# A state-space layer on one core: three of the six carry copies per chunk move from GpSimd to ScalarE

## Chip, cores, metric

The kernel runs on one core of one Trainium2 chip, as one launch. The metric is the device time in microseconds (us), from the first to the last instruction of that core with what lies around them; 3 runs of the kernel before gave a median of 5826.39 us (5824.25 to 5832.24).

## What is computed

Eight images of 96 channels and 64 x 64 pixels go through two layers. The first is a mixture of four small experts (96 to 192 to 96 with a GELU, the best two of four by a router, added to the input). The second is a Mamba layer over the 4096 pixels of an image, once forward and once in reverse. Cut to what matters:

```python
x = x + scale * sum(gate_e * (gelu(x @ fc1_e + b1_e) @ fc2_e + b2_e))      # experts
x_in = concatenate([layernorm(x), layernorm(x)[:, ::-1]])                  # forward and reverse
xr, z = split(x_in @ W_in); xr = silu(causal_conv4(xr) + conv_b)
dt, Bm, Cm = softplus(...), ..., ...                                       # from xr @ W_xproj
def step(h, inp):                                                          # 192 x 16 states
    h = exp(dt_t[:, :, None] * A) * h + (dt_t * x_t)[:, :, None] * B_t[:, None, :]
    return h, einsum('ben,bn->be', h, C_t)
y = (ys + xr * D) * silu(z);  out = (forward + reverse) @ W_out * 0.5 + x
```

The recurrence over the 4096 pixels is the core of it: 192 x 16 = 3072 states per image and direction.

## The kernel before, in words

**Tiling.** The 3072 states are 24 tiles (`NT`) of 128 partitions, in six batches (`NB`) of four (`BATCH`). The pixels are cut into chunks of 512 (`CH`), 8 per direction and image. One chunk in one direction is a **body**; there are 8 x 16 = 128 of them, forward ones (`rev` 0) and reverse ones (`rev` 1), even and odd ones in turn (`odd`). Bodies are numbered 0 to 127 through the run, 0 to 15 in an image, of which 0 to 7 are forward. The even bodies also carry the experts' work of one more piece of the next image: adding up the experts (`Y2`, PE), its copy `copy_x2` (L1020, ScalarE), the layer norm, and the load `load_piece` of the next piece of x (`xp`), on which the first expert product (`hidden`, L708) waits.

**A tile's way.** ScalarE writes exp(dt * A) of a tile into one of three PSUM banks (`exp_dA`, L1105, `RING` = 3, two tiles ahead of the scan). VectorE scans the tile over the 512 pixels (`scan`, L1386), in place in `X`, with the last pixel of the chunk before as start value (`carry`). When the four tiles of a batch are scanned, GpSimd copies their last pixel (the first one in reverse) out of `X` into `carry` (`times_c`, L1490, 128 x 4 elements), and then overwrites the batch in place with its product with C (L1492). TensorE sums the states of the product (`sum_states`, L817), which frees the slot of `X` for another batch. The input dt * x * B of the next batches is made by GpSimd for the low two (`times_b`, L1482) and by VectorE for the high four (L1370).

**The order of the work** is written out by hand, one in-order list for each engine, joined by counting semaphores.
- VectorE, in body n: scans 0 to 23; `make_dt` (L1358) ahead of scans 4 and 6; the product of B ahead of scans 7, 11, 15 and 19; `gate_y` (L1391) ahead of scan 6 (for the y of the body before, where a reverse body is finished) and ahead of scan 13 in reverse bodies; three `gate_hidden` (L1350) ahead of scans 14, 15 and 16.
- ScalarE has one slot after each exponential. Slot i issues the exponential of tile i + 2, which waits for scan i - 1 (all of batch s when i is 4(s+1)). Behind it: slot 0 `seed_x` (L1034, even bodies) and `softplus_start` (L1075, L1077); slot 1 `copy_bc` (L1086) and L1081; slot 2 and 3 the other softplus; slot 5 `copy_b`, `evacuate` (L1115) and slot 5 or 6 `seed` (L1110); slot 6 `copy_x2` in even bodies; slots 7 to 10 the layer norm; slot 11 three GELUs with table loads on both sides (L990, L981); slots 12 and 16 `copy_b`; slot 19 the SiLUs (L1060, L1065) with table loads.
- GpSimd, in body n: `times_x` low (L1463), batch 0, `times_x` high, batches 1 and 2, `times_b` for body n + 1, `normalise` (L1455, even bodies), batch 3, `times_b`, batches 4 and 5. Batch 5 is thus done when body n + 1 has begun.
- TensorE sums batches 4 and 5 of body n - 1 in body n. In an odd body they stand behind `hidden(3)`; in an even body between three expert products and the other three (L762), which end `Y2`. Then y_begin (L811), the sum of batch 0, more expert work, the sum of batch 1, the gate rows (L753) and the projections (L783).
- SyncE issues all transfers in one queue, with waits between them. In that order: the store of `bc` (waits for `copy_bc`), the loads of B (wait until that store has landed), the store of the low dt (waits for `times_x` low), `load_piece`.

**The wait of the carry.** `times_c` waits for the fourth scan of its batch, copies, counts `s_carry` up, waits for that count (GpSimd's own copy has to be done before the product overwrites `X`), and multiplies. VectorE waits for `s_carry` at the first tile of a batch one body later.

Of the kernel before, what the change touches and what calls it, by code (L numbers as in the profile page):

```python
# [6 lines left out]
IMGS, C, PIX = 8, 96, 4096  # L7
# [3 lines left out]
CH = 512  # L11
NCH = PIX // CH
NT = DI * NST // P
# [6 lines left out]
BODIES = 2 * NCH  # L20
# [4 lines left out]
BATCH = 4  # L25
NB = NT // BATCH
# [26 lines left out]
def slot(par, s):  # L53

    return 3 + s if s < LOW else HIGH_SLOTS[par][s - LOW]
# [195 lines left out]
def moe_mamba(nc, A):  # L251
    f32, bf16 = mybir.dt.float32, mybir.dt.bfloat16
    ALU, ACT, AX = mybir.AluOpType, mybir.ActivationFunctionType, mybir.AxisListType
    ctx = ExitStack()
    with ctx:
        def sb(name, shape, dt=f32):
            return ctx.enter_context(nc.sbuf_tensor(name, shape, dt))

        def sem(name):
            return ctx.enter_context(nc.semaphore(name))  # L260
# [72 lines left out]
        X = sb("X", [P, SLOTS, BATCH, CH])  # L333
        carry = sb("carry", [P, NT])
# [59 lines left out]
        s_scan = sem("h_ready")  # L394
        s_seen = sem("batch_scanned")
        s_carry = sem("carry_ready")
        s_hc = sem("hC_ready")
        s_sum = sem("y_summed")
        s_ev = sem("y_evacuated")
# [17 lines left out]
        s_tail = sem("last_chunk")  # L417

        block = ctx.enter_context(nc.Block())

# [543 lines left out]
        def _(act):  # L966
            A_ = nc.scalar.activation
# [104 lines left out]
            def softplus_start(k, u, b):  # L1072

                act.wait_ge((s_shi, s_slo)[k], b * 32 + 32)
                A_(LOG[k], begin(u, f"D{k}")[0:ROWS_OF[k], :], ACT.Abs).then_inc(s_sp[k], 1)  # L1075
                act.wait_ge(s_sp[k], b * 3 + 1)
                A_(LOG[k], LOG[k], ACT.Exp, scale=-1.0).then_inc(s_sp[k], 1)  # L1077
# [18 lines left out]
            def exp_dA(n, i, par):  # L1096
# [7 lines left out]
                dt = lo[:, group - HIGH, :] if i < LOW * BATCH else hi[:, par, group, :]  # L1104
                A_(p_a[i % RING][:, :], dt, ACT.Exp, scale=amat[:, column(i):column(i) + 1]).then_inc(s_exp, 1)  # L1105

            def seed(n, low, par):

                act.wait_ge(s_ev, n * 2 + (2 if low else 3))
                A_(p_y[:, :], xr[low][:, par, :], ACT.Copy, scale=dvec[low][:, :]).then_inc(s_seed, 1)  # L1110
# [51 lines left out]
            def body(img, q, rev, odd, head, last, before, p0, u, even, ahead):  # L1162
                n, pc = body_number(img, q, rev, odd), piece_number(img, q, rev)
                par, nxt = odd, 1 - odd
                nrev = (rev == 1) != (last and odd == 1)
                for i in range(NT):
                    if i + LEAD < NT:
                        exp_dA(n, i + LEAD, par)
                    else:
                        exp_dA(n + 1, i + LEAD - NT, nxt)  # L1170

                    if i == 0:
                        if not odd:
                            seed_x(u, pc)
                        softplus_start(1, u, n + 1)
                    if i == 1:
                        copy_bc(u, n + 1)
                        softplus_log(1, n + 1)
                    if i == 2:
                        softplus_start(0, u, n + 1)  # L1180
                    if i == 3:
                        softplus_log(0, n + 1)
                    if i == 5:
                        copy_b(n, 0, par)
                        if before == 0:
                            evacuate(n - 1, 0, img * NCH + (NCH - 1 if rev else q * 2 + odd - 1))
                            seed(n, 1, par)
                    if i == 6 and before != 0:
                        seed(n, 1, par)
                    if i == 6:  # L1190
                        if before == 1:
                            seed_out(u, finished(img, q, rev, odd)[2])
                        if not odd:
                            copy_x2(u, pc - 1)
                    if i == 7 and not odd:
                        ln_centred(u, pc - 1)
                    if i == 8:
                        if before == 1:
                            copy_out(u)
                        copy_b(n, 1, par)  # L1200
                    if i == 9 and not odd:
                        copy_gates(u)
                    if i == 10 and not odd:
                        ln_rstd(u, pc - 1)
                    if i == 11:
                        gelu(u, range(3, 6) if odd else range(3))
                    if i == 12:
                        copy_b(n, 2, par)
                    if i == 13 and not rev:
                        evacuate(n, 1, img * NCH + q * 2 + odd)  # L1210
                        seed(n, 0, par)
                    if i == 14 and rev:
                        seed(n, 0, par)
                    if i == 16:
                        copy_b(n, 3, par)
                    if i == 19:
                        silu_x(u, par)
                        if nrev:
                            silu_z(u, nxt)
                        main_tables()  # L1220

            bodies(act, body)
            act.wait_ge(s_tail, 1)
            A_(xf[:, :], p_b[0:C, :], ACT.Copy).then_inc(s_tail, 1)

# [2 lines left out]
        def _(dve):  # L1228
# [144 lines left out]
            def scan(n, i, rev, par, head):  # L1373
                s, j = divmod(i, BATCH)
                if j == 0:
                    if s < LOW:
                        dve.wait_ge(s_bl, n * LOW + (s + 1))
                    else:
                        dve.wait_ge(s_bh, n * HIGH + (s - LOW + 2))
                    if not head:  # L1380
                        dve.wait_ge(s_carry, n * NB + (s + 2 - NB))
                dve.wait_ge(s_exp, n * NT + (i + 1))
                a, h = p_a[i % RING][:, :], X[:, slot(par, s), j, :]
                if rev:
                    a, h = a[:, ::-1], h[:, ::-1]
                V.tensor_tensor_scan(h, a, h, 0.0 if head else carry[:, i:i + 1], ALU.mult, ALU.add).then_inc(s_scan, 1)  # L1386
# [58 lines left out]
        def _(pool):  # L1445
            G = nc.gpsimd
            pool.sem_inc(s_hc, 1)
            pool.sem_inc(s_xn, 1)
            pool.sem_inc(s_carry, 1)
            G.memset(wr[:, :], 0.0).then_inc(s_wr, 1)  # L1450

            def normalise(pc):
# [32 lines left out]
            def times_c(n, s, par, rev):  # L1485
                if s == 0:
                    pool.wait_ge(s_c, n * 64 + 64)
                pool.wait_ge(s_scan, n * NT + (BATCH * (s + 1) + 8))
                pool.sem_inc(s_seen, 1)
                G.tensor_copy(carry[:, BATCH * s:BATCH * s + BATCH], X[:, slot(par, s), :, 0 if rev else CH - 1]).then_inc(s_carry, 1)  # L1490
                pool.wait_ge(s_carry, n * NB + (s + 2))
                G.tensor_tensor(batch(par, s), batch(par, s), quads(cR, par, s), ALU.mult).then_inc(s_hc, 1)  # L1492


# [78 lines left out]
```

## Time and profile before

| | |
|---|---|
| median of 3 runs | 5826.39 us (5824.25 to 5832.24) |
| the profiled execution | 5823.86 us |
| its span, first to last instruction | 5822.1 us |
| busy VectorE / GpSimd | 5275.9 us (91%) / 5157.2 us (89%) |
| busy TensorE / ScalarE | 4627.1 us (79%) / 4528.6 us (78%) |
| mean granted TensorE clock | 0.821 |
| moved by DMA | 959.63 MB, 165 GB/s |

A row of a timeline gives the start in us from the span's start, the duration in us, the engine, the line of the kernel, the operation with output and inputs, how many instructions are merged, and in brackets how long the engine was idle before it and what ended that. A row of the waits gives the waiting engine and line, what it waited for, the sum in us, how many times, and the longest. A group row gives the line, engine, operation, shapes and count, then busy us and mean ns of one, then the idle time before these instructions and what ended most of it.

### The profile page before, as it was taken

The page shows a single profiled execution, that of the slowest core. Times are in us where ns is not written, and L with a number is a line of the kernel's source. Part 1 is how long each engine was busy: PE and PEld are TensorE (multiplying, and loading weights), DVE is VectorE, ACT ScalarE, POOL GpSimd, SP SyncE. Part 2 cuts the span into 40 slices and gives each one's busy share as a digit, 9 for nine tenths or more (in the row PEclk, how much of TensorE's full clock was granted, in tenths as well). Part 3 has the DMA queues.
Part 4 walks back from the last instruction along what each step waited for, and adds up shares of the span by engine and source line. Part 5 has one row for each costly group of instructions (what it writes and reads, how often), then busy time and mean ns, then how long its engine had stood idle before and what let it go on. Part 6 is the DMA issues. An engine that isn't in the chain of part 4 may idle for free.

```text
span 5822.1 us, 66909 instructions
## 1 busy us (share of the span) xinstructions
PE 4627.1 (79%) x13259; PEld 1367.2 (23%) x13259; DVE 5275.9 (91%) x4497; ACT 4528.6 (78%) x6861; POOL 5157.2 (89%) x2128
## 2 busy tenths in 40 slices
PE   8877887778877788777887788777887778877887
PEld 3222222222222222222222222222222222222222
DVE  2499999999999999899999999999999999999998
ACT  3588778787878877787877877878777878788786
POOL 0299999999999989999999999999999999899998
PEclk8887888878887888887887888887888888888888
DMA  4377767767767677677677677677776776776776
GB/s 109 83 169 172 171 164 170 174 160 176 176 163 174 161 173 173 159 172 170 163 170 170 164 172 169 163 173 164 170 175 164 168 176 160 173 173 161 170 174 153
DMA packets 419916, 959.63 MB, mean 165 GB/s; under 512 B 56944, under 2 KB 57193, under 8 KB 384984
## 3 DMA queue, kind: packets, MB, share of 16 engines
q1 hardware_dynamic: 419544, 955.73, 69.1%
q14 instruction: 268, 2.20, 0.2%
q8 instruction: 104, 1.70, 0.1%
HBM read 771.41 MB, written 184.11 MB: 164 GB/s over the span
## 4 chain that ended last, share of the span: by engine, by line
DVE 23%; issue 21%; PE 19%; DMA 14%; ACT 12%; POOL 5%; SPq 3%; DVEq 1%; ACTq 1%; POOLq 0%
DVE X L1386 15%; DMA bc_d<-bc 6%; DVE X L1370 5%; PE ps L783 4%; ACT ps L1105 3%; POOL X L1492 3%; PE ps L762 3%; DMA xp<-in_x 3%; PE ps L708 3%; PE ps L817 2%; DVE hid L1350 2%; PE ps L788 2%; DMA lo_d<-bc 2%; SPq L541 1%; DMA lo<-lo_d 1%
## 5 line engine op out<-in xcount | busy, mean ns | idle before, releaser
L1492 POOL TENSOR_TENSOR X<-X,cR 128x2048 f32<-128x2048 f32 x768 | 3478.2, 4529 | 61.8 <-POOL carry L1490 0.2
L1386 DVE TENSOR_TENSOR_SCAN X<-ps,carry,X 128x512 f32<-128x512 f32 x2688 | 3264.8, 1262 | 156.0 <-ACT ps L1105 134.1
L1105 ACT ACTIVATE ps<-hi,amat 128x512 f32<-128x512 f32 x2048 | 1374.6, 682 | 659.0 <-DVE X L1386 655.8
L1482 POOL TENSOR_TENSOR X<-lo,bR 128x2048 f32<-128x2048 f32 x258 | 1168.0, 4527 | 36.5 <-DMA lo<-lo_d 35.5
L1370 DVE TENSOR_TENSOR X<-hi,ps 128x2048 f32<-128x2048 f32 x512 | 1159.1, 2264 | 11.2 <-PE ps L817 9.9
L817 PE MATMUL ps<-X,red 128*32 128x512 f32 x6144 | 896.2, 663 | 330.4 <-POOL X L1492 328.8
L783 PE MATMUL ps<-win,w_u 97*128 97x512 f32 (+1 forms) x2080 | 1106.3, 681 | 1.8 <-ACT xr L1060 0.9
L1105 ACT ACTIVATE ps<-lo,amat 128x512 f32<-128x512 f32 x1026 | 687.0, 677 | 132.4 <-DVE X L1386 90.7
L798 PE MATMUL ps<-xr,wd 128*96 128x512 f32 (+1 forms) x520 | 458.0, 979 | 321.9 <-ACT xr L1060 272.6
L708 PE MATMUL ps<-xp,w 96*128 96x512 f32 x768 | 493.6, 775 | 103.4 <-DMA xp<-in_x 102.0
L783 PEld LDWEIGHTS ps<-win,w_u 97*128 97x128 f32 (+1 forms) x2080 | 372.0, 189 | 658.6 <-issue 644.7
L1386 DVE TENSOR_TENSOR_SCAN X<-ps,X 128x512 f32<-128x512 f32 x384 | 445.9, 1205 | 33.7 <-ACT ps L1105 33.7
L762 PE MATMUL ps<-hid,w 128*96 128x512 f32 x852 | 440.2, 652 | 40.1 <-ACT ps L1034 29.8
L1350 DVE TENSOR_TENSOR hid<-ps,hid 128x512 f32<-128x512 f32 x432 | 288.3, 669 | 158.5 <-PE ps L753 157.3
L799 PE MATMUL ps<-xr,wd 65*96 65x512 f32 (+1 forms) x520 | 407.3, 878 | 0.0
L1490 POOL COPY carry<-X 128x4 f32<-128x4 f32 x768 | 143.7, 187 | 287.7 <-DVE X L1386 286.5
L817 PEld LDWEIGHTS ps<-X,red 128*32 128x32 f32 x6144 | 129.9, 113 | 1027.2 <-POOL X L1492 569.8
L981 ACT ACT_TABLE_LOAD x263 | 337.4, 1283 | 4.6
L990 ACT ACTIVATE hid<-ps,b 128x512 f32<-128x512 f32 x432 | 274.6, 685 | 56.7 <-PE ps L708 37.5
L788 PE MATMUL ps<-win,w_g 97*128 97x512 f32 x256 | 178.9, 787 | 154.1 <-ACT xr L1060 154.1
L1093 ACT ACTIVATE ps<-bR 128x512 f32<-128x512 f32 x512 | 298.1, 582 | 0.0
L1455 POOL TENSOR_TENSOR xnp<-xc,sq 96x512 f32<-96x512 f32 x71 | 90.1, 1268 | 222.9 <-ACT sq L1053 222.9
(125 smaller groups left out, 4124.9 us busy)
## 6 DMA issues: line engine op xcount, KB each, us to landing
hi<-hi_d SPq DMA_DIRECT2D x516, 512.0 KB, 8.4
bR<-bc_d SPq DMA_DIRECT2D x516, 256.0 KB, 4.5
cR<-bc_d SPq DMA_DIRECT2D x516, 256.0 KB, 7.2
lo<-lo_d SPq DMA_DIRECT2D x516, 256.0 KB, 4.7
hi_d<-S SPq DMA_DIRECT2D x258, 256.0 KB, 8.1
y_d<-yf SPq DMA_DIRECT2D x128, 256.0 KB, 9.6
yb<-y_d SPq DMA_DIRECT2D x112, 256.0 KB, 9.0
win<-xn_d SPq DMA_DIRECT2D x130, 196.3 KB
```

The costliest lines, as they stand in the source:

```text
L708: ready(u, f"H{m}", mm(begin(u, f"H{m}")[:, :], w1[:, P * m:P * m + P], xp[:, :], start=True, stop=True))
L762: mm(p_all[u.at["Y2"][0]][0:C, :], w2[:, m, :], hid[:, m, :], start=False, stop=False, skip_group_check=True)
L783: last = mm(out[0:m, :], w_u[:, t, a:a + m], win[:, par, at:at + CH], start=(t == 0), stop=(t == TAPS - 1))
L798: mm(out[0:m, :], w_d[0][:, a:a + m], xr[0][:, par, :], start=True, stop=False)
L799: ready(u, name, mm(out[0:m, :], w_d[1][:, a:a + m], xr[1][0:DR + 1, par, :], start=False, stop=True))
L817: last = mm(p_y[GRP * j:GRP * j + GRP, :], red[:, :], X[:, slot(par, s), j, :], start=False, stop=(s in (LOW - 1, NB - 1)), skip_group_che ...
L1105: A_(p_a[i % RING][:, :], dt, ACT.Exp, scale=amat[:, column(i):column(i) + 1]).then_inc(s_exp, 1)
L1350: free(u, f"G{m}", V.tensor_tensor(hid[:, m, :], begin(u, f"G{m}")[:, :], hid[:, m, :], ALU.mult))
L1370: V.tensor_tensor(X[:, slot(par, s), :, :], hi[:, par, HIGH:2 * HIGH, :], p_b[:, :].unsqueeze(1).to_broadcast([P, BATCH, CH]), ALU.mult).t ...
L1386: V.tensor_tensor_scan(h, a, h, 0.0 if head else carry[:, i:i + 1], ALU.mult, ALU.add).then_inc(s_scan, 1)
L1482: G.tensor_tensor(batch(par, s), lo[:, LOW:2 * LOW, :].unsqueeze(1).to_broadcast([P, 2, 2, CH]), quads(bR, par, s), ALU.mult).then_inc(s_b ...
L1492: G.tensor_tensor(batch(par, s), batch(par, s), quads(cR, par, s), ALU.mult).then_inc(s_hc, 1)
```

## The change

A new semaphore `s_ca` counts carries kept by ScalarE. The carries of batches 0, 3 and 5 are copied by ScalarE (`keep_carry`: a Copy activation of the same 128 x 4 elements), those of batches 1, 2 and 4 by GpSimd as before. ScalarE's copies stand in slots 4 (batch 0), 16 (batch 3) and slot 0 of the next body (batch 5). In slot 0 the copy stands behind `seed_x` and `softplus_start`; in slots 4 and 16 it follows the exponential directly. In batches 0, 3 and 5 GpSimd's `times_c` no longer waits for the scan and no longer copies, but waits for ScalarE's copy and then multiplies. VectorE waits for the semaphore of the engine that kept the carry. The last body's batch 5 has its copy at ScalarE's end.

```diff
+        s_ca = sem("carry_kept_by_scalar")
...
+        BY_SCALAR = (0, 3, NB - 1)
+        BY_POOL = tuple(s for s in range(NB) if s not in BY_SCALAR)
+
+        def carry_of(par, s, rev):
+
+            return carry[:, BATCH * s:BATCH * s + BATCH], X[:, slot(par, s), :, 0 if rev else CH - 1]
+
+        def carries_kept(n, s):
+
+            if s in BY_SCALAR:
+                return s_ca, n * len(BY_SCALAR) + BY_SCALAR.index(s) + 1
+            return s_carry, n * len(BY_POOL) + BY_POOL.index(s) + 1
...
+            def keep_carry(n, s, par, rev):
+
+                act.wait_ge(s_scan, n * NT + (BATCH * (s + 1) + 8))
+                A_(*carry_of(par, s, rev), ACT.Copy).then_inc(s_ca, 1)
...
                         if not odd:
                             seed_x(u, pc)
                         softplus_start(1, u, n + 1)
+                    if i == 0 and before is not None:
+                        keep_carry(n - 1, NB - 1, nxt, before)
+                    if i in (4, 16):
+                        keep_carry(n, i // BATCH - 1, par, rev)
                     if i == 1:
                         copy_bc(u, n + 1)
...
             bodies(act, body)
+            keep_carry(IMGS * BODIES - 1, NB - 1, 1, 1)
...
                     if not head:
-                        dve.wait_ge(s_carry, n * NB + (s + 2 - NB))
+                        semaphore, value = carries_kept(n - 1, s)
+                        dve.wait_ge(semaphore, value)
...
-            pool.sem_inc(s_carry, 1)
...
             def times_c(n, s, par, rev):
                 if s == 0:
                     pool.wait_ge(s_c, n * 64 + 64)
-                pool.wait_ge(s_scan, n * NT + (BATCH * (s + 1) + 8))
-                pool.sem_inc(s_seen, 1)
-                G.tensor_copy(carry[:, BATCH * s:BATCH * s + BATCH], X[:, slot(par, s), :, 0 if rev else CH - 1]).then_inc(s_carry, 1)
-                pool.wait_ge(s_carry, n * NB + (s + 2))
+                if s in BY_POOL:
+                    pool.wait_ge(s_scan, n * NT + (BATCH * (s + 1) + 8))
+                    pool.sem_inc(s_seen, 1)
+                    G.tensor_copy(*carry_of(par, s, rev)).then_inc(s_carry, 1)
+                semaphore, value = carries_kept(n, s)
+                pool.wait_ge(semaphore, value)
                 G.tensor_tensor(batch(par, s), batch(par, s), quads(cR, par, s), ALU.mult).then_inc(s_hc, 1)
```

## Rows read from the trace of the kernel before

**Rows 1.** The page, part 1: busy time of each engine.
```profile
PE 4627.1 (79%) x13259; PEld 1367.2 (23%) x13259; DVE 5275.9 (91%) x4497; ACT 4528.6 (78%) x6861; POOL 5157.2 (89%) x2128
```
**Rows 2.** The page, part 5: the groups of the carry, the scan and the exponential.
```profile
L1492 POOL TENSOR_TENSOR X<-X,cR 128x2048 f32<-128x2048 f32 x768 | 3478.2, 4529 | 61.8 <-POOL carry L1490 0.2
L1386 DVE TENSOR_TENSOR_SCAN X<-ps,carry,X 128x512 f32<-128x512 f32 x2688 | 3264.8, 1262 | 156.0 <-ACT ps L1105 134.1
L1105 ACT ACTIVATE ps<-hi,amat 128x512 f32<-128x512 f32 x2048 | 1374.6, 682 | 659.0 <-DVE X L1386 655.8
...
L1490 POOL COPY carry<-X 128x4 f32<-128x4 f32 x768 | 143.7, 187 | 287.7 <-DVE X L1386 286.5
```
**Rows 3.** Waits over the whole span.
```profile
POOL carry L1490 <- DVE X L1386: 286.5, 211, 3.5
...
DVE hid L1350 <- PE ps L753: 157.3, 83, 29.9
...
ACT x2p L1020 <- PE ps L766: 113.5, 46, 15.6
PE ps L708 <- DMA xp<-in_x: 102.0, 59, 3.0
...
DVE yr L1391 <- PE ps L817: 93.3, 39, 8.4
```
**Rows 4.** Waits in the forward half of image 4 (bodies 64 to 71).
```profile
DVE hid L1350 <- PE ps L753: 6.1, 6, 1.9
```
**Rows 5.** One line: the smallest ScalarE instruction of the kernel (setup).
```profile
L1146 ACT ACTIVATE amat<-amat x1: 207/207/207, 108.8 to 108.8; 128x24 f32<-128x24 f32 x1
```
**Rows 6.** Timelines of an even reverse body (44), first on ScalarE, then GpSimd, TensorE, VectorE.
```profile
2157.74 0.69 ACT L1105 ACTIVATE ps<-lo,amat 128x512 f32<-128x512 f32 x1 [0.48 <-DVE X L1386]
...
2159.49 0.63 ACT L1077 ACTIVATE S<-S 64x512 f32<-64x512 f32 x1
...
2160.72 0.59 ACT L1086 ACTIVATE bc<-ps 32x512 f32<-32x512 f32 x1
...
2164.86 1.29 ACT L1105 ACTIVATE ps<-lo,amat 128x512 f32<-128x512 f32 x2
...
2158.40 0.19 POOL L1490 COPY carry<-X 128x4 f32<-128x4 f32 x1
2158.66 4.54 POOL L1492 TENSOR_TENSOR X<-X,cR 128x2048 f32<-128x2048 f32 x1
...
2171.63 0.19 POOL L1490 COPY carry<-X 128x4 f32<-128x4 f32 x1 [1.21 <-DVE X L1386]
...
2164.14 1.92 PE L817 MATMUL ps<-X,red 128*32 128x512 f32 x16
...
2176.47 2.84 PE L708 MATMUL ps<-xp,w 96*128 96x512 f32 x6 [1.02 <-DMA xp<-in_x]
...
2166.22 0.68 DVE L1391 TENSOR_TENSOR yr<-ps,sz 128x512 f32<-128x512 f32 x1
...
2180.37 0.69 DVE L1391 TENSOR_TENSOR yr<-ps,sz 128x512 f32<-128x512 f32 x1 [0.83 <-PE ps L817]
```
**Rows 7.** Timelines of an even forward body (68): GpSimd, TensorE, ScalarE, VectorE.
```profile
3205.55 0.19 POOL L1490 COPY carry<-X 128x4 f32<-128x4 f32 x1
...
3210.39 1.06 PE L817 MATMUL ps<-X,red 128*32 128x512 f32 x8 [2.63 <-POOL X L1492]
...
3216.81 0.59 ACT L1020 ACTIVATE x2p<-ps 96x512 f32<-96x512 f32 x1 [3.34 <-PE ps L766]
...
3218.01 1.28 DVE L1386 TENSOR_TENSOR_SCAN X<-ps,carry,X 128x512 f32<-128x512 f32 x1 [1.02 <-ACT ps L1105]
```
**Rows 8.** Timelines of an odd forward body (51): GpSimd, TensorE, VectorE.
```profile
2467.84 0.19 POOL L1490 COPY carry<-X 128x4 f32<-128x4 f32 x1
...
2484.64 1.94 PE L817 MATMUL ps<-X,red 128*32 128x512 f32 x8 [0.32 <-POOL X L1492]
...
2493.47 0.69 DVE L1350 TENSOR_TENSOR hid<-ps,hid 128x512 f32<-128x512 f32 x1 [0.38 <-PE ps L753]
```

## Prediction, made before the changed kernel was run

> **What bounds the kernel now.** I read the busy times first [rows 1]: VectorE and GpSimd are both near 90%, so the page alone can't say which one sets the pace. The groups [rows 2] say more. GpSimd stands idle 286.5 us ahead of its carry copy until VectorE's scan is done [rows 2, 3], ScalarE stands idle 655.8 us for the same scans, and the scans wait 156.0 us, mostly for exponentials. So in most bodies VectorE is the pace and GpSimd meets it once. Going through the 127 complete bodies of the trace, I find that meeting point: batch 2, where GpSimd waits in 121 of them; a delay or a gain on GpSimd of less than that wait (1.6 us in the mean) ends there. Rows 6 show the same for batch 1 in a reverse body (1.21 us idle). What matters is therefore only what reaches another engine between the batch 5 of one body and the batch 2 of the next. Three such places exist; the waits there are 157.3 us at L1350 and 93.3 us at L1391 on VectorE, and 113.5 us at L1020 on ScalarE, the prologue's included [rows 3].
> First, in odd forward bodies TensorE waits for the product of batch 1 (0.32 us [rows 8]), does its gate rows and projections, and VectorE then waits for the third gate row (0.38 us [rows 8]). Second, in even forward bodies TensorE waits for the product of batch 5 (2.63 us), ends the experts' sum late, ScalarE waits 3.34 us to copy it, and the scans wait for ScalarE (1.02 us) [rows 7]. Third, in even reverse bodies VectorE waits at its gate (0.83 us); TensorE is late there because the first expert product waited 1.02 us for the piece of x [rows 6], as in 59 cases of the run [rows 3]. That load stands behind copy_bc of ScalarE's slot 1 in SyncE's queue, not behind GpSimd.
>
> **The change, part by part.**
> *The copy on GpSimd goes, three per body.* Copy start to product start is 0.26 us (2158.40 and 2158.66 [rows 6]), of which 0.05 us would overlap anyway; I count 0.25 us of GpSimd's time per copy where it has work waiting. 3 x 128 x 0.25 is 96 us of busy and issue time, nearly all into the wait at batch 2.
> *The copy on ScalarE comes.* The trace has none of that size. The nearest rows are 0.207 us for 24 columns on ScalarE [rows 5] and 0.187 us for these four on GpSimd [rows 2]; ScalarE's neighbours overlap by 0.1 us (an instruction of 0.63 us at 2159.49, the next one 0.54 later). I take 0.19 us long and 0.15 us of the queue, between 0.1 (full overlap) and 0.3 (none, and an issue gap). The Trainium skill ("VectorE: DVE Perf Modes", section "The TRN2 errata") has a rule against such an edit: a ScalarE instruction that reads SBUF pays a fixed latency, 224 cycles for any length, worst in short ones. An estimate from it is 228 cycles, 0.19 us for four columns, and 384 of them exposed in full would cost 73 us; the trace agrees on the fixed part (0.207 us for 24 columns) [rows 5], and the sum goes by the rows.
> *Where ScalarE's time lands.* Slot 16 lies where ScalarE waits for scans: nothing. In odd bodies slots 0 and 4 end with room too. In even bodies ScalarE is behind from slot 1 on: the exponential of tile 6 starts at about 2165.5 (the second of the pair at 2164.86 [rows 6]), 3 us after scan 3. There slot 0's copy moves copy_bc by 0.15 us, and with it store, B loads, load_piece, the piece of x and the reverse gate wait: 32 even reverse bodies x 0.15 = +5 us. In even forward bodies the later wait for the experts' sum swallows it, mostly.
> *Batch 0: the carry comes later than GpSimd could start.* In even bodies the copy ends near 2166.4, so the product starts near 2166.6 where it started at about 2164.6. GpSimd's next batch waits for a scan (1.21 us idle [rows 6]), TensorE sums batch 0 late anyway: nothing in reverse. In odd bodies the copy is ready about when GpSimd is.
> *Batch 3* moves by the exponential in front: scan end to product was 0.17 + 0.26 us, and becomes 0.69 + 0.1 + 0.17 = about 0.95 us. That is a loss of 0.5 us where GpSimd was waiting (24 bodies) and a gain or nothing elsewhere; batches 4 and 5 take it up.
> *Batch 5 is the dangerous one.* Its copy stands behind seed_x and softplus_start: the exponential of slot 0 runs at 2157.74, the last softplus instruction until 2160.12 [rows 6], the copy until 2160.25, GpSimd starts at about 2160.4 instead of 2158.66: 1.75 us late in an even reverse body, and about 1.6 in an odd one. The product then ends at 2164.95 where TensorE begins the sums of batches 4 and 5 at 2164.14 and needs batch 5 at 2165.1: no delay in this body. In others TensorE was waiting for it, and is delayed by 1.0 to 1.7 us. VectorE's gate ahead of scan 6 is then next; here it stands at 2166.22 against sums that end at 2166.06. Bodies in which the sums end earlier have the slack by which they can be later. Going through all reverse bodies, the slack falls short by 0.5 us in about six: +3 us. Even reverse bodies get their experts' sum later, which fills ScalarE's slots 6 to 10 with 0.5 to 1 us; the wait at the gate ahead of scan 13, set by the piece of x, covers it.
> *Forward bodies.* GpSimd comes to batch 5 late there (3 us after the last scan; copy at 3205.55 [rows 7], 2467.84 [rows 8]), later than the new carry (ready 2.1 to 2.7 us after the last scan). So batches 5, 0 and sometimes 3 each gain 0.25 us, and batch 1 in odd bodies comes 0.5 us earlier. The wait for the third gate row shrinks by that or by all it has. In the forward half of one image the waits at L1350 are 6.1 us in 6 cases [rows 4]; four are the odd bodies' (1.9, 0.3, 0.4, 1.6 us), worth 0.25 + 0.3 + 0.4 + 0.5 = 1.5 us, times 8 images: -12 us. Even forward bodies split: half have GpSimd so late that batch 5 gains 0.25 to 0.5 us (16 x 0.35 = -5 us); about ten have batch 5 early, are delayed by up to 1.2 us and hand 0.8 of it to the scans through ScalarE's copy_x2, which is without a wait in 18 or more of the 64 even bodies today (46 waits [rows 3]): +8 us. Net +3.
> *Issue and queues.* GpSimd, VectorE and ScalarE each keep one wait per batch; SyncE's waits on the products of batch 0 and on times_x (L1463) have 2 us or more to spare behind the B loads. No transfer is added.
> **Sum:** +5 +3 -12 +3 = -1 us against the profiled 5823.86 us, so 5822.9; the median of the runs lies 2.5 us above the profiled execution, so I say 5825.4 us. A measurement can tell about 0.2%, 12 us, from no change.
>
> **Rivals.**
> *A: no measurable change* (the sum above). For it: the wait at batch 2 in 121 bodies, and that gains and losses fall into different bodies. Against: the terms are small differences. Chance 0.44; its own range is 5814 to 5837.
> *B: GpSimd is nearer to being the bound than I think*, and its 96 us count. For it: 89% busy [rows 1], TensorE waiting for the products in every forward body. Each forward body would give 0.5 us (64 x 0.5 = -32), with the rest as above near -25: 5801 us.  Against: what is saved after batch 2 can only be spent before the next batch 2. Chance 0.28.
> *C: slower, by the late carry of batch 5.* The wait for the scan is replaced by one for a copy queued behind softplus. It decides once TensorE's delay is more than the slack at VectorE's gate ahead of scan 6 (0.16 us in body 44 [rows 6]) or than ScalarE's room in slots 6 to 10. If 0.5 us of the 1.0 to 1.7 us comes through in each of the 56 bodies (most reverse ones, a few forward), that is +28 us, less the 12 of the forward half where this holds and plus the 0.3 price of the copy in 32 bodies (+5): 5850 us. For it: in even bodies ScalarE is already the late one [rows 6, 7]. Against: the reverse bodies hold a wait of VectorE for another reason. Chance 0.28.
> The skill's rule at full price (73 us) would need ScalarE on the path at all three places; slot 16 alone excludes a third, and it lies outside my range.
> The change can't fail to act: the copies are on another engine's list whatever the timing.
>
> **Numbers.** Case A is the likeliest: 5825.4 us. The range reaches into both others: 5804 to 5852. Faster by over 0.2%: 0.28; within: 0.44; slower: 0.28.
>
> **What the profile after will show.** Right: 384 copies left on GpSimd, busy about 72 us less there; 384 ScalarE copies near 0.19 us; in reverse bodies the product of batch 5 starts 2.6 us after the body's first exponential; the gate-row waits of odd forward bodies smaller by about 12 us, the even reverse waits at L1391 larger by about 5. Wrong: more than 15 us of new waiting at L1391 ahead of scan 6 or at the scans behind copy_x2 (then C), or odd forward bodies shorter by over 1 us each (then B).

## The result

On the chip of the first runs, the changed kernel took 5806.99 us (median of 10 runs, 5789.53 to 5822.45) against 5826.27 us for the kernel before (median of 10 runs beside them). The ratio is 0.9967, with a 95% interval of 0.9953 to 0.9980: 0.33% faster, beyond the 0.2% that counts as a change here. The forecast was 5825.4 us and no measurable change (0.44), with a range of 5804 to 5852 that holds the result. A second set of runs on another chip gave 0.9970 (0.9957 to 0.9982).

The page of the profiled execution after (5808.04 us, 15.8 less than the profiled one before), its head, part 1 and the groups that answer to [rows 1, 2]:

```profile
span 5805.3 us, 65999 instructions
...
PE 4574.3 (79%) x13259; PEld 1355.1 (23%) x13259; DVE 5277.1 (91%) x4497; ACT 4564.4 (79%) x7245; POOL 5092.1 (88%) x1744
...
L1519 POOL TENSOR_TENSOR X<-X,cR 128x2048 f32<-128x2048 f32 x768 | 3475.4, 4528 | 186.8 <-ACT carry L1125 154.5
L1412 DVE TENSOR_TENSOR_SCAN X<-ps,carry,X 128x512 f32<-128x512 f32 x2688 | 3263.1, 1261 | 165.1 <-ACT ps L1120 138.0
L1120 ACT ACTIVATE ps<-hi,amat 128x512 f32<-128x512 f32 x2048 | 1375.7, 682 | 633.3 <-DVE X L1412 630.0
```

GpSimd has 384 instructions and 65 us of busy time less, ScalarE 384 instructions more. VectorE does the same work in the same time (1.2 us apart). GpSimd stands idle 154.5 us for ScalarE's copies, a wait that did not exist. And TensorE is busy 52.8 us less with the same 13259 matmuls: something there runs faster. The mean granted clock of the profiled execution rose from 0.821 to 0.831, and over the 10 runs it is 0.834.

The waits over the span that answer to [rows 3]:

```profile
POOL carry L1516 <- DVE X L1412: 223.0, 137, 3.1
...
POOL X L1519 <- ACT carry L1125: 154.5, 119, 4.6
DVE hid L1375 <- PE ps L768: 141.6, 70, 30.6
ACT x2p L1035 <- PE ps L781: 123.4, 67, 13.8
...
PE ps L723 <- DMA xp<-in_x: 87.7, 53, 3.4
...
DVE yr L1417 <- PE ps L832: 72.9, 40, 8.3
```

VectorE's two waits for TensorE fall by 15.7 us (L1375, was L1350) and 20.4 us (L1417, was L1391): twice the whole gain is in these two lines, and part of it is given back elsewhere. ScalarE's wait at its copy of the experts' sum rises from 46 cases to 67.

Where a body's time went, from scan 0 of a body to scan 0 of the next, summed over the trace by kind (us, profiled executions): even forward 1369.1 before, 1367.0 after; odd forward 1359.4, 1346.3; even reverse 1452.1, 1446.3; odd reverse 1317.5, 1319.9. The four differences add up to -18.6 us; with the time before body 0 (+0.8) and the last body (+1.1) they make the 16.8 us of the span, up to rounding.

The same even reverse body as in [rows 6], 44, after (ScalarE, then GpSimd, TensorE and VectorE):

```profile
2158.80 0.69 ACT L1120 ACTIVATE ps<-lo,amat 128x512 f32<-128x512 f32 x1 [0.48 <-DVE X L1412]
...
2161.09 0.19 ACT L1125 ACTIVATE carry<-X 128x4 f32<-128x4 f32 x1
2161.18 0.67 ACT L1120 ACTIVATE ps<-lo,amat 128x512 f32<-128x512 f32 x1
...
2166.63 0.19 ACT L1125 ACTIVATE carry<-X 128x4 f32<-128x4 f32 x1
...
2161.36 4.54 POOL L1519 TENSOR_TENSOR X<-X,cR 128x2048 f32<-128x2048 f32 x1 [2.03 <-ACT carry L1125]
...
2165.07 1.95 PE L832 MATMUL ps<-X,red 128*32 128x512 f32 x16
...
2167.38 0.68 DVE L1417 TENSOR_TENSOR yr<-ps,sz 128x512 f32<-128x512 f32 x1
```

ScalarE's copy of batch 5 comes 2.29 us after the body's first exponential, GpSimd's product starts at 2161.36, 2.56 us after that exponential, where it was 0.92 [rows 6]. The copy is 0.19 us long, but the next exponential starts 0.09 us after it: it takes half its length from the queue. VectorE's gate still finds the sums done (2167.02). So batch 5 is 1.64 us later behind the exponential than before, 1.75 in the forecast, and harmless here, as forecast.

The odd forward body 51 of [rows 8], after (GpSimd, TensorE, VectorE):

```profile
2478.83 1.27 POOL L1488 TENSOR_TENSOR S<-S,xr 128x512 f32<-128x512 f32 x1
2480.05 0.19 POOL L1516 COPY carry<-X 128x4 f32<-128x4 f32 x1
...
2484.90 1.93 PE L832 MATMUL ps<-X,red 128*32 128x512 f32 x8 [0.33 <-POOL X L1519]
...
2494.00 0.69 DVE L1375 TENSOR_TENSOR hid<-ps,hid 128x512 f32<-128x512 f32 x1
```

The body starts (scan 0) at 2466.13, before at 2465.23. TensorE's sum of batch 1 starts 18.8 us into it instead of 19.4, and VectorE's wait of 0.38 us for the third gate row is gone.

### The profile page after: what moved, and what is told of

The parts are those of the page before. It is cut to its first block, busy times and chain, and to the rows that moved or that the text cites. A ratio compares the mean times of both kernels' runs of the same rounds, so it can differ in the third digit from the quotient of the medians.

```text
span 5805.3 us, 65999 instructions
## 1 busy us (share of the span) xinstructions
PE 4574.3 (79%) x13259; PEld 1355.1 (23%) x13259; DVE 5277.1 (91%) x4497; ACT 4564.4 (79%) x7245; POOL 5092.1 (88%) x1744
## 4 chain that ended last, share of the span: by engine, by line
DVE 22%; issue 21%; PE 15%; DMA 14%; POOL 12%; ACT 12%; SPq 3%; DVEq 1%; ACTq 1%; POOLq 0%
DVE X L1412 14%; POOL X L1519 8%; DMA bc_d<-bc 6%; DVE X L1395 5%; PE ps L777 3%; POOL X L1507 3%; ACT ps L1120 3%; DMA lo<-lo_d 3%; PE ps L798 3%; DMA lo_d<-bc 2%; DVE hid L1375 2%; DMA xp<-in_x 2%; PE ps L723 2%; PE ps L832 2%; SPq L556 1%
## 5 line engine op out<-in xcount | busy, mean ns | idle before, releaser
L1519 POOL TENSOR_TENSOR X<-X,cR 128x2048 f32<-128x2048 f32 x768 | 3475.4, 4528 | 186.8 <-ACT carry L1125 154.5
L723 PE MATMUL ps<-xp,w 96*128 96x512 f32 x768 | 471.6, 744 | 88.8 <-DMA xp<-in_x 87.7
L1375 DVE TENSOR_TENSOR hid<-ps,hid 128x512 f32<-128x512 f32 x432 | 287.0, 666 | 142.3 <-PE ps L768 141.6
L813 PEld LDWEIGHTS ps<-xr,wd 128*96 128x96 f32 (+1 forms) x520 | 130.1, 278 | 605.4 <-issue 547.3
```

The lines of the kernel that those rows point to most:

```text
L723: ready(u, f"H{m}", mm(begin(u, f"H{m}")[:, :], w1[:, P * m:P * m + P], xp[:, :], start=True, stop=True))
L813: mm(out[0:m, :], w_d[0][:, a:a + m], xr[0][:, par, :], start=True, stop=False)
L1375: free(u, f"G{m}", V.tensor_tensor(hid[:, m, :], begin(u, f"G{m}")[:, :], hid[:, m, :], ALU.mult))
```

## What made TensorE faster

Even reverse body 40 shows it. First the kernel before, TensorE from the sums of batches 4 and 5 to the gate, and VectorE's gate:

```profile
1984.51 1.92 PE L817 MATMUL ps<-X,red 128*32 128x512 f32 x16
1986.37 2.81 PE L762 MATMUL ps<-hid,w 128*96 128x512 f32 x6
...
1993.49 1.10 PE L775 MATMUL ps<-sq,mean 96*96 96x512 f32 x2
1997.07 5.48 PE L708 MATMUL ps<-xp,w 96*128 96x512 f32 x6 [2.48 <-DMA xp<-in_x]
...
2004.01 0.69 DVE L1391 TENSOR_TENSOR yr<-ps,sz 128x512 f32<-128x512 f32 x1 [3.42 <-PE ps L817]
```

Then the changed kernel, the same body:

```profile
1987.90 1.06 PE L832 MATMUL ps<-X,red 128*32 128x512 f32 x8
1990.98 1.06 PE L832 MATMUL ps<-X,red 128*32 128x512 f32 x8 [2.01 <-POOL X L1519]
1991.98 2.81 PE L777 MATMUL ps<-hid,w 128*96 128x512 f32 x6
...
1998.65 1.10 PE L790 MATMUL ps<-sq,mean 96*96 96x512 f32 x2
2001.31 2.84 PE L723 MATMUL ps<-xp,w 96*128 96x512 f32 x6 [1.56 <-DMA xp<-in_x]
...
2005.21 0.69 DVE L1417 TENSOR_TENSOR yr<-ps,sz 128x512 f32<-128x512 f32 x1 [0.35 <-PE ps L832]
```

The late product of batch 5 makes TensorE wait 2.01 us early in the body. All that follows comes that much later, up to the expert products, whose time is set by the piece of x. So the idle time ahead of the expert products is 1.56 us instead of 2.48, and the same six matmuls take 2.84 us instead of 5.48. The windows of the two kernels (last columns: granted clock, DMA share, GB/s), before:

```profile
1988.30:1997.00 8.70, 6.15 (x24) 1.53 (x22) 8.70 (x8) 8.02 (x15) 7.86 (x4) 0.97 0.72 174
1997.00:2002.50 5.50, 5.43 (x10) 1.87 (x10) 3.60 (x3) 3.72 (x5) 3.55 (x3) 0.50 0.90 197
```

and after:

```profile
1992.50:2001.20 8.70, 7.25 (x27) 2.20 (x25) 8.60 (x7) 7.13 (x13) 8.62 (x4) 1.00 0.68 175
2001.20:2004.20 3.00, 2.89 (x10) 1.18 (x14) 3.00 (x3) 2.95 (x5) 1.66 (x3) 1.00 0.79 186
```

The granted clock was 0.50 (1.2 GHz) during the expert products before, and 1.00 (2.4 GHz) after. Behind them stand the sum of batch 1 and VectorE's gate ahead of scan 13, whose wait falls from 3.42 to 0.35 us; 0.81 us of this comes back at the exponential of tile 14, which ScalarE brings late. Over the 32 even reverse bodies, the expert products took under 3.5 us in 11 before and in 16 after (19 in the second profile).

In the mean over these 32 bodies the six products start 18.80 us into the body before and 18.79 after, so the piece of x did not come earlier. They take 4.00 us before and 3.71 after, what follows up to the gate 1.36 and 1.22, and the gate starts 0.44 us earlier. That is 9.3 us for the products and 4.5 for what follows, of the 18.7 us by which the wait falls; the rest is VectorE coming to the gate later. The same 9.3 us are all that these products have in the 52.8 us that TensorE is busy less. The granted clock rose in other bodies too: 0.879 to 0.894 in even reverse ones, 0.788 to 0.801 in odd reverse, 0.731 to 0.745 in odd forward, 0.875 to 0.877 in even forward. What raised it there was not followed.

## The experiments

Two theories. **Theory 1**: GpSimd's time is what pays, in forward bodies. **Theory 2**: the lateness of batch 5 pays, since it moves TensorE's idle time away from the expert products. A third, that the lateness costs and is hidden in the sum, was put beside them in the first set. Every kernel ran in 5 rounds against the kernel before on the same chip (first four: one chip; next four: another; last four: a third). The kernel before took 5801.50, 5819.80 and 5822.47 us on these, so ratios are compared, and absolute times only within one set. The times in the expectations of the first set were written beside the 5826.27 us of the kernel before on the first chip, and are read here as ratios to that.

**1. no_copies** (the carries of 0, 3 and 5 are left out altogether: the scans of these batches start every chunk from zero, so the kernel computes something else)
```diff
 def keep_carry(n, s, par, rev):
-    act.wait_ge(s_scan, n * NT + (BATCH * (s + 1) + 8))
-    A_(*carry_of(par, s, rev), ACT.Copy).then_inc(s_ca, 1)
+    pass
...
+    else:
+        pool.wait_ge(s_scan, n * NT + (BATCH * (s + 1) + 8))
     G.tensor_tensor(batch(par, s), batch(par, s), quads(cR, par, s), ALU.mult).then_inc(s_hc, 1)
...
-                        dve.wait_ge(semaphore, value)
+                        dve.wait_ge(*((s_ca, 1) if s in BY_SCALAR else (semaphore, value)))
...
+            G.memset(carry[:, :], 0.0).then_inc(s_ca, 1)
```


> The carries of batches 0, 3 and 5 are not kept by anyone (their scans start every chunk from zero): GpSimd waits for the scan and multiplies at once, ScalarE has no copy. Theory 1 (what counts is GpSimd's time, and only in odd forward bodies; late carries of batch 5 cost little): the third gate-row waits of odd forward bodies fall from 23 us to about 10 us as in the changed kernel, total 5800 to 5812 us. Theory 2 (the gain is mostly the TensorE clock, which rose from 0.821 to about 0.834 because the late product of batch 5 shifts TensorE's work in reverse bodies): without the late carries the granted clock stays near 0.82 and the total is 5812 to 5822 us. Theory 3 (the late carries do cost, hidden in the sum): 5785 to 5798 us.

Measured: ratio 0.9987 (0.9975 to 1.0000), clock 0.8257. The forward odd waits fell to 5.6 us, below all others, and yet the gain is smaller than the changed kernel's. Theory 1 expected a ratio of 0.9955 to 0.9976, theory 2 0.9976 to 0.9993, theory 3 0.9929 to 0.9951: the time is theory 2's, and theory 3 is out. All of GpSimd's saving without any lateness is worth about 0.13% here.

**2. both_copy** (the lateness alone, for all three batches: GpSimd copies too, after ScalarE)
```diff
+    else:
+        pool.wait_ge(s_ca, carries_kept(n, s)[1])
+        pool.sem_inc(s_seen, 1)
+        G.tensor_copy(spare[:, ...], X[:, slot(par, s), :, 0 if rev else CH - 1]).then_inc(s_spare, 1)
-    semaphore, value = carries_kept(n, s)
+    semaphore, value = carries_kept(n, s) if s in BY_POOL else (s_spare, carries_kept(n, s)[1])
```


> As the changed kernel, but GpSimd still makes a copy of its own (to a spare tile) after ScalarE's for batches 0, 3 and 5, so that it saves nothing and has only the lateness. Theory 1: the forward gain is gone and the lateness costs up to 10 us: 5828 to 5845 us, third gate-row waits of odd forward bodies back at 20 us or more. Theory 2: the clock rises all the same (0.83 or more) and most of the gain stays: 5808 to 5820 us.

Measured: 1.0006 (0.9993 to 1.0019), clock 0.8340. The forward odd waits are back at 29 us, as theory 1 says; the clock is up and the expert products are under 3.5 us in 29 of 32 even reverse bodies, as theory 2 says. The time is inside theory 1's range (1.0003 to 1.0032) and outside theory 2's (0.9969 to 0.9989): here the clock rose and no time came of it. That the two effects cancel is a reading, not something that this kernel shows.

**3. five_first** (batch 5's copy ahead of seed_x and softplus_start)
```diff
+                    if i == 0 and before is not None:
+                        keep_carry(n - 1, NB - 1, nxt, before)
                     if i == 0:
                         if not odd:
                             seed_x(u, pc)
                         softplus_start(1, u, n + 1)
-                    if i == 0 and before is not None:
-                        keep_carry(n - 1, NB - 1, nxt, before)
```


> As the changed kernel, but batch 5's copy on ScalarE stands directly behind the exponential of slot 0, ahead of seed_x and softplus_start; the product of batch 5 then starts about 1.0 us after the last scan instead of 2.2 to 2.8. Theory 1: its lateness was hidden in reverse bodies, so 5800 to 5810 us, the same as the changed kernel within 0.1%, and the 4 us of waiting ahead of scan 6 in odd reverse bodies go. Theory 2: the clock falls back toward 0.82 and the time rises to 5812 to 5822 us. Theory 3: 5790 to 5798 us.

Measured: 0.9975 (0.9961 to 0.9989), clock 0.8285. It lies on the edge between the two ranges (theory 1 0.9955 to 0.9972, theory 2 0.9976 to 0.9993), near the changed kernel and nominally a little slower; inconclusive by itself.

**4. k5** (only batch 5 on ScalarE, behind softplus_start)
```diff
-        BY_SCALAR = (0, 3, NB - 1)
+        BY_SCALAR = (NB - 1,)
...
             def keep_carry(n, s, par, rev):
 
+                if s not in BY_SCALAR:
+                    return
```
(These two lines in `keep_carry` stand in every kernel below that changes `BY_SCALAR`.)

> Only batch 5's carry is kept by ScalarE, behind softplus_start; 0 and 3 stay on GpSimd. Theory 1: one of three savings, in forward bodies only: gate-row waits of odd forward bodies 18 us instead of 23, total 5818 to 5826 us. Theory 2: batch 5 is what shifts TensorE's work, so the clock is at 0.83 or more and the total is 5805 to 5813 us.

Measured: 0.9965 (0.9952 to 0.9979), clock 0.8347; the expert products under 3.5 us in 27 of 32 bodies. Batch 5 alone gives as much as all three. Theory 1 allowed 0.9986 to 1.0000 and is missed; theory 2 said 0.9964 to 0.9977. The medians of the runs on this chip, 5785.95 us here and 5781.01 for five_first, stand the other way round from their ratios, so these two can't be ranked.

**5. changed_again** (the changed kernel as it is, second chip)

> The changed kernel once more, so that it stands beside the others on one chip. Both theories: 0.3% faster than the kernel before (0.995 to 0.998), mean clock 0.834, forward odd gate-row waits near 10 us.

Measured: 0.9970 (0.9957 to 0.9982), clock 0.8348, forward odd waits 8.5 us.

**6. k03** (batches 0 and 3 on ScalarE, 5 on GpSimd)
```diff
-        BY_SCALAR = (0, 3, NB - 1)
+        BY_SCALAR = (0, 3)
```


> Batches 0 and 3 kept by ScalarE, batch 5 by GpSimd as before. Theory 2 (the late product of batch 5 in reverse bodies takes TensorE's idle time from right ahead of the expert products, so that they run at the full clock): the clock stays at 0.822 to 0.826, the expert products of even reverse bodies run in under 3.5 us in about 11 of 32 bodies, and the gain is at most what GpSimd saves: ratio 0.997 to 1.000. Theory 1 (GpSimd's time alone): two of three savings, ratio 0.997 to 0.998 with forward odd waits near 14 us.

Measured: 0.9976 (0.9965 to 0.9988), clock 0.8276, forward odd waits 17.9 us, expert products under 3.5 us in 16 of 32. So GpSimd's time without a late batch 5 is worth something too, about 14 us; both theories had this ratio in their range. Two signs of theory 2 were missed: it expected the clock at 0.822 to 0.826 and fast products in about 11 bodies.

**7. late5** (only batch 5, GpSimd copies too, after ScalarE)
```diff
-        BY_SCALAR = (0, 3, NB - 1)
+        BY_SCALAR = (NB - 1,)
...
+    else:
+        pool.wait_ge(s_ca, carries_kept(n, s)[1])
+        pool.sem_inc(s_seen, 1)
+        G.tensor_copy(spare[:, ...], X[:, slot(par, s), :, 0 if rev else CH - 1]).then_inc(s_spare, 1)
-    semaphore, value = carries_kept(n, s)
+    semaphore, value = carries_kept(n, s) if s in BY_POOL else (s_spare, carries_kept(n, s)[1])
```


> Only batch 5 is touched: ScalarE keeps its carry behind softplus_start, and GpSimd still makes a copy of its own after it, so that nothing is saved and only the lateness is left. Theory 2: clock 0.833 or more, expert products of even reverse bodies under 3.5 us in 25 or more of 32, and the time falls by 5 to 15 us (ratio 0.9975 to 0.999). Theory 1: no saving, so ratio 1.000 to 1.003.

Measured: 1.0010 (0.9997 to 1.0023), clock 0.8320, expert products under 3.5 us in 27 of 32. Half of theory 2 failed: the fast products came and the clock rose (to 0.832, 0.833 expected), and no time came of it, which is theory 1's range (1.000 to 1.003). But the kernel has a flaw for this purpose: GpSimd's copy stands behind ScalarE's, so the product of batch 5 starts 3.03 us into an even reverse body instead of 2.68 (median), later than in any kernel that gained. Experiment 12 is without it.

**8. k05** (batches 0 and 5 on ScalarE)
```diff
-        BY_SCALAR = (0, 3, NB - 1)
+        BY_SCALAR = (0, NB - 1)
```


> Batches 0 and 5 kept by ScalarE, 3 by GpSimd. If batch 3 on ScalarE is a loss (its carry comes 0.5 us later where GpSimd waits), this is faster than the changed kernel by 3 to 10 us; if it is a gain or nothing, it is the same or slower by up to 5 us. Clock 0.834 by theory 2.

Measured: 0.9965 (0.9951 to 0.9979) in 6 runs, clock 0.8357. The same as the changed kernel: batch 3's place on ScalarE makes no difference that these runs can tell.

**9. k5_again** (experiment 4 once more, third chip)

> Only batch 5's carry on ScalarE, once more, as the reference of the other three on one chip: ratio 0.995 to 0.998, clock 0.834. If it comes out at 0.999 or above, the first reading of it was luck.

Measured: 0.9973 (0.9961 to 0.9985), clock 0.8325, and expert products under 3.5 us in 18 of 32 bodies, where the same kernel had 27 on the first of the three chips. A count from one profile thus moves by 9 without any change of the kernel.

**10. k5_first** (batch 5 alone, its copy directly behind the exponential)
```diff
-        BY_SCALAR = (0, 3, NB - 1)
+        BY_SCALAR = (NB - 1,)
...
+                    if i == 0 and before is not None:
+                        keep_carry(n - 1, NB - 1, nxt, before)
                     if i == 0:
                         if not odd:
                             seed_x(u, pc)
```


> Only batch 5 on ScalarE, its copy directly behind the exponential, ahead of seed_x and softplus_start. Theory 1 (GpSimd's time is what pays, the lateness costs): at least as fast as batch 5 behind softplus, 0.995 to 0.9965. Theory 2 (the lateness pays through TensorE's clock): clock back to 0.826 to 0.829, and slower than behind softplus by 5 to 12 us: ratio 0.998 to 0.9995.

Measured: 0.9986 (0.9971 to 1.0002), clock 0.8234. The product of batch 5 starts 1.13 us into an even reverse body, the expert products are under 3.5 us in only 7 of 32, and VectorE's waits at the gate ahead of scan 13 are 85 us (78 before). On one chip with experiment 9, it took 5813.84 us against 5803.06: the same instructions, one of them earlier, and slower, as theory 2 says. The intervals of the two ratios overlap, though; experiment 12 adds to this comparison.

**11. k5_behind_seed** (batch 5 alone, between seed_x and softplus_start)
```diff
                         if not odd:
                             seed_x(u, pc)
+                        if before is not None:
+                            keep_carry(n - 1, NB - 1, nxt, before)
                         softplus_start(1, u, n + 1)
-                    if i == 0 and before is not None:
-                        keep_carry(n - 1, NB - 1, nxt, before)
```


> Only batch 5 on ScalarE, its copy behind seed_x in even bodies and ahead of softplus_start in all: between the two places. Theory 1: 0.9955 to 0.997. Theory 2: clock near 0.831 and a ratio between those of the two other places. If both effects are real and balance, this is the fastest of the three, near 0.996.

Measured: 0.9983 (0.9968 to 0.9998), clock 0.8238 (theory 2 expected 0.831): like the early place, and not the fastest of the three. The product starts 1.53 us into the even reverse body, and the clock is that of the kernel before.

**12. late5_own** (the lateness of batch 5 alone, GpSimd's own copy first; `BY_SCALAR` is `(NB - 1,)`)
```diff
+    else:
+        pool.wait_ge(s_scan, n * NT + (BATCH * (s + 1) + 8))
+        pool.sem_inc(s_seen, 1)
+        G.tensor_copy(spare[:, ...], X[:, slot(par, s), :, 0 if rev else CH - 1]).then_inc(s_spare, 1)
+        pool.wait_ge(s_spare, carries_kept(n, s)[1])
     semaphore, value = carries_kept(n, s)
     pool.wait_ge(semaphore, value)
```


> Batch 5's product waits for ScalarE's copy behind softplus_start as in the variant with batch 5 alone, but GpSimd makes its own copy first, while it waits in reverse bodies. So the lateness in reverse bodies is exactly that of batch 5 alone, and in forward bodies, where GpSimd is late by itself, the copy's 0.25 us is not saved. Theory 1: the forward saving is gone: ratio 0.9995 to 1.002. Theory 2: the clock (0.833) keeps the gain: 0.997 to 0.9985.

Measured: 0.9976 (0.9963 to 0.9989), clock 0.8329, expert products under 3.5 us in 25 of 32. Here GpSimd saves nothing: it makes all six copies and waits besides. Its timeline in even reverse body 40, with its own copy and the wait for ScalarE's behind it:

```profile
1990.70 0.19 POOL L1524 COPY spare<-X 128x4 f32<-128x4 f32 x1
1992.25 4.56 POOL L1528 TENSOR_TENSOR X<-X,cR 128x2048 f32<-128x2048 f32 x1 [1.35 <-ACT carry L1129]
```

A kernel with more work and one wait more is 0.24% faster than the kernel before, and the interval excludes no gain. Theory 1 said 0.9995 to 1.002. This shows the first half of theory 2, that the lateness by itself can pay; the second half, that it pays through TensorE's idle time, stays argued. It also fits where the clock rose in its profile: from 0.879 to 0.904 in even reverse bodies and from 0.788 to 0.805 in odd reverse ones, against 0.875 to 0.874 and 0.731 to 0.735 in even and odd forward ones. Its even reverse bodies are 21.9 us shorter in the sum than those of the kernel before, on another chip; that is no proof by itself, as k03 has the same 21.9 us there without the lateness.

Experiments 9 to 12 ran side by side on one chip. The two kernels with the late product (k5_again, late5_own) took 5803.5 us in the mean of 24 runs, the two with the early one (k5_first, k5_behind_seed) 5813.4 in 24 runs: 9.9 us apart, with a standard deviation of 7 to 10 us among the runs of one kernel. All four have batch 5's copy on ScalarE, and late5_own alone saves GpSimd nothing.

**Taken together.** Counted in the profiled executions, in us of VectorE's waiting: A is the third gate row of odd forward bodies, B the gate ahead of scan 13 in even reverse ones, C the exponential ahead of scan 14 in the same, D the gate ahead of scan 6 in odd reverse ones. "Fast" is how many of 32 even reverse bodies had expert products under 3.5 us; "start" is when the product of batch 5 starts after scan 0 of an even reverse body (median, us); the clock is the mean over the runs, for the kernel before over the 34 runs of the first set.

```
kernel            ratio   clock   start  fast    A     B     C    D
before            1.0000  0.823   1.20    11    23.4  77.9   2.1  0.0
no_copies         0.9987  0.826   0.59    11     5.6  66.4   1.5  0.0
k5_first          0.9986  0.823   1.13     7    16.9  85.0   1.7  0.3
k5_behind_seed    0.9983  0.824   1.53    10    27.4  71.0   1.4  0.3
k03               0.9976  0.828   1.27    16    17.9  57.5   3.7  1.2
five_first        0.9975  0.829   1.03    15    10.1  53.2   0.8  0.2
late5_own         0.9976  0.833   2.75    25    21.3  36.8  12.2  4.2
k5_again          0.9973  0.833   2.68    18    21.7  58.6   4.8  3.6
changed_again     0.9970  0.835   2.68    19     8.5  54.8   5.0  3.9
changed           0.9967  0.834   2.68    16    10.6  59.2  10.2  4.1
k5                0.9965  0.835   2.68    27    17.8  26.6  12.9  4.4
k05               0.9965  0.836   2.68    20    16.4  50.7  11.7  5.5
both_copy         1.0006  0.834   3.04    29    29.1  17.9  22.2  8.6
late5             1.0010  0.832   3.03    27    27.8  31.9  14.8  7.9
```

A to D and "fast" come from one profile each, on different chips, so only large differences count. Column B of k5, both_copy and five_first is also smaller because the products start 0.35 to 0.45 us earlier in the body than in the kernel before, 11 to 14 us over 32 bodies. All three ran on the first of the three chips, of which there is no profile of the kernel before, so chip and edit can't be told apart there.

Every kernel whose batch 5 starts 2.68 us or later has a clock of 0.832 to 0.836; every other one has 0.823 to 0.829. GpSimd's saving without lateness raises it as well, a little: 0.826 to 0.829 in no_copies, k03 and five_first. The six with 2.68 or 2.75 have ratios of 0.9965 to 0.9976, the five earlier changed ones 0.9975 to 0.9987: a mean difference of 0.12%, 7 us, which is small beside the single intervals, and late5_own (0.9976) is no faster than five_first (0.9975) and k03 (0.9976), which save GpSimd more. In late5 and both_copy, 0.3 us later still, nothing is left of the gain. C and D are 6.3 us larger in late5 than in late5_own, while the ratios differ by 0.34%, 20 us: the two columns explain a part of the loss, and the rest was not followed.

No kernel tried is faster than the changed one beyond its interval.

## Why the prediction was right or wrong

The range held, and the likeliest case did not come true: it said no change, and the kernel is 0.33% faster. Point by point:

- **ScalarE's copy.** Forecast 0.19 us long and 0.15 us of the queue; measured 0.192 us, and 0.098 us from its start to the next one's (medians of 384). A loss of 73 us, the estimate at full price, did not come. The Trainium skill ("ScalarE: Activation LUTs", section "What ACT_TABLE_LOAD costs") has back-to-back activations overlap by about 93 ns, and the trace agrees (0.192 less 0.098 is 0.094 us).
- **GpSimd's side.** 384 copies went; busy 65 us less, forecast about 72.
- **Odd forward bodies.** Forecast -12 us. The waits for the third gate row went from 23.4 to 10.6 us, and the bodies' sum changed by -13.1. The mechanism and the size of this wait are right, and no_copies and both_copy (5.6 and 29.1 us) show the cause. That the sum agrees so well is partly a balance: waits ahead of scans 14 and 19 fell by 6.7 us more, and 8.2 us more came in ahead of scan 0 of the next body.
- **Odd reverse bodies, the gate ahead of scan 6.** Forecast +3 us, measured +4.1 (again +3.9); the bodies' sum +2.4.
- **Even forward bodies.** Forecast +3, measured -2.1, the difference of larger terms: the waits at the gate and ahead of the scans behind copy_x2 (scans 9 and 10) fell by 12.2 us, where the forecast had a loss, while those ahead of scans 5, 14 and 16 grew by 9.1. In the second profile of the changed kernel the sum is +4.1, so the sign of this term is not settled.
- **Even reverse bodies.** This is the step that failed, and the largest part of the miss: +5 forecast, -5.8 measured. The text said "+5 us" and that "the wait at the gate ahead of scan 13, set by the piece of x, covers it". The wait is set by the piece of x and by how fast the six products behind it run, and that isn't constant: 2.8 us at 2.4 GHz (granted clock 1.00), up to 5.5 us at 1.2 GHz (0.50). The forecast took TensorE's durations from rows and moved only their starts. In its place: that wait fell by 18.7 us (77.9 to 59.2), 8.1 came back ahead of scan 14 and 2.3 ahead of scan 10, and the bodies' sum fell by 5.8 us (18.1 in the second profile).
- **The range** held by luck in part: its lower end, 5804 us, was set only to reach into rival B, and the measured 5806.99 us lies below the range given to the likeliest case (5814 to 5837).
- **Rival B** had the right side and nearly the right time (5801 us) for a reason that is only half the truth: GpSimd's saving alone gives 0.13% to 0.25%, without the lateness (no_copies, k03, five_first). Its sign, odd forward bodies shorter by over 1 us each, did not show: they are shorter by 0.41 us.
- **Rival C** named the right mechanism, with the wrong sign for the size that it has here. At 2.68 us a late batch 5 gives more than it takes; at 3.03 us (late5, both_copy) nothing is left of the gain. C's own terms (28 less 12 plus 5) give a time near 5847 us and not 5850, which changes nothing.

Shown: that the mean clock follows the place of batch 5's copy, and that lateness alone can make the kernel faster (late5_own). Only argued: that the idle time right ahead of the expert products is what decides. In the kernel before, the bodies with fast products had TensorE idle 1.40 us right ahead of them in the mean and the slow ones 2.16, and in the changed kernel 0.82 and 1.96. Over all 32 bodies that idle time is 1.90 us in the kernel before, 1.73 to 2.07 in the five kernels with an early product and 0.74 to 1.53 in the eight profiles with a late one. All this agrees, but no kernel changed that idle time by itself. Open: why the two gains don't add (0.13% to 0.25% and 0.24% would make 0.37% to 0.49%, and the changed kernel has 0.33% and 0.30%; with intervals of about 0.13% to either side, this may be noise), and why 0.3 us more lateness costs all of the gain.

## What to carry to other kernels

A wait that the profile puts down to an engine has two parts, when that engine could start and how fast it ran; where the granted clock moves between 0.5 and 1.0, moving an idle gap by 1 or 2 us can change durations as well as starts, and a sum made with fixed durations misses that. Before calling a saved instruction the cause of a gain, build the kernel that has its side effect without its saving, and make sure that it has no more of the side effect than the original. A tiny copy can go onto an engine that is behind, where its neighbours overlap it, if the engine that waits for it has that much slack.

## What the runs showed of the hardware

Within one kernel on one chip, time and granted clock go together from run to run: in the 34 runs of the kernel before in the first set the clock lay between 0.818 and 0.829, the time between 5778.15 and 5817.40 us, with a correlation of -0.87 and 3.1 us less for each 0.001 of clock. Which of the two drives the other these runs don't show. Between kernels that does not hold: late5 has 0.832 and gains nothing. Chips differ too: the same kernel before took 5801.50 us on one and 5822.47 us on another (medians), more than the whole effect, so that only ratios on one chip tell anything here.
